# Norms of q and k on VectorE one period later in an attention layer's software pipeline

**Profile.** How to read it: one execution, slowest core, us unless ns; L and a number is a source line. 1 busy time by engine, 2 the same in 40 slices (tenths; PEclk the granted TensorE clock), 3 DMA queues, 4 the chain that set the end, 5 groups by cost and what they waited for, 6 DMA issues and landing times.

```text
span 873.1 us, 19926 instructions
## 1 busy us (share of the span) xinstructions
PE 742.2 (85%) x7366; PEld 426.1 (49%) x7366; DVE 733.2 (84%) x2198; ACT 526.7 (60%) x1054; POOL 244.6 (28%) x246
## 2 busy tenths in 40 slices
PE   3755888878989888898988888988888999999998
PEld 2522544434555443355544435643355665656665
DVE  7788889998988999899899999889963688777775
ACT  2621687877667878776787887788995222121211
POOL 5510354444443545434454543100000000000000
PEclk9955899998989999899999999999999999999999
DMA  6253001023140012314001231400011101111100
GB/s 206 59 145 89 1 3 50 26 63 86 57 116 2 26 51 62 86 51 122 3 25 50 58 82 60 123 2 3 2 38 61 31 32 37 48 49 48 49 26 24
DMA packets 53627, 46.94 MB, mean 54 GB/s; under 512 B 7734, under 2 KB 47257, under 8 KB 53532
## 3 DMA queue, kind: packets, MB, share of 16 engines
q1 hardware_dynamic: 51532, 43.37, 17.7%
q10 hardware_dynamic: 2000, 2.31, 0.8%
HBM read 28.61 MB, written 16.78 MB: 52 GB/s over the span
## 4 chain that ended last, share of the span: by engine, by line
DVE 39%; PE 36%; ACT 14%; DMA 4%; issue 3%; SPq 1%; ACTq 1%; DVEq 0%; POOL 0%; POOLq 0%
DVE maxj L877 11%; ACT probs L762 10%; DVE mfull L881 9%; PE sc L1333 7%; PE ov L1419 6%; PE mx L1474 4%; PE mx L1198 4%; DVE picked L1119 4%; PE sc L1250 3%; PE mx L1223 3%; PE mx L1333 2%; DMA xin<-in_L_attn_x_dram 2%; DVE xnT L1025 2%; PE sc L1245 2%; DVE hhi L1025 2%
## 5 line engine op out<-in xcount | busy, mean ns | idle before, releaser
L762 ACT ACTIVATE probs<-sc,escale 128x512 f32<-128x512 f32 (+1 forms) x640 | 379.6, 650 | 74.5 <-PE sc L1250 64.3
L626 POOL TENSOR_TENSOR wlook<-wlook,picked 128x484 f32<-128x484 f32 x144 | 178.0, 1243 | 256.4 <-DVE picked L1119 255.9
L877 DVE CUSTOM_DVE_ANT_0 maxj<-mx,causal 128x128 bf16<-128x128 f32 (+3 forms) x512 | 219.3, 485 | 13.5 <-PE mx L1223 11.8
L881 DVE TENSOR_REDUCE mfull<-mx 128x1 f32<-128x512 f32 x256 | 162.8, 682 | 25.2 <-PE mx L1223 24.9
L1419 PE MATMUL ov<-probs,vaug 128*32 128x256 f32 (+1 forms) x2560 | 163.4, 374 | 0.0
L1223 PE MATMUL mx<-ks,qs 48*128 48x512 f16 (+3 forms) x768 | 118.7, 346 | 47.9 <-DVE mfull L881 20.5
L1250 PE MATMUL sc<-qs,ks 50*128 50x256 f16 (+1 forms) x1280 | 119.9, 266 | 28.0 <-ACT probs L762 27.3
L1419 PEld LDWEIGHTS ov<-probs,vaug 128*32 128x32 f32 x2560 | 68.0, 111 | 71.0 <-issue 43.5
L571 POOL TENSOR_TENSOR rstd<-var,minus_half 128x4 f32<-128x4 f32 (+1 forms) x12 | 15.4, 1284 | 290.7 <-DVE var L817 290.7
L716 ACT ACTIVATE probs<-sc,gate_scale 128x512 f32<-128x512 f32 x40 | 27.5, 687 | 111.9 <-PE sc L1333 81.2
L1250 PEld LDWEIGHTS sc<-qs,ks 50*128 50x128 f16 x1280 | 47.8, 96 | 85.1 <-ACT probs L762 66.2
(11 more groups left out here) (156 smaller groups left out, 1226.0 us busy)
## 6 DMA issues: line engine op xcount, KB each, us to landing
parts_scratch<-parts SPq DMA_DIRECT2D x16, 512.0 KB, 3.2
qs<-parts_scratch SPq DMA_DIRECT2D x90, 64.0 KB, 2.3
ks<-parts_scratch SPq DMA_DIRECT2D x90, 64.0 KB, 2.3
xres<-in_L_attn_x_dram SPq DMA_DIRECT2D x32, 128.0 KB, 2.2
x_scratch<-x2t SPq DMA_DIRECT2D x32, 128.0 KB, 1.7
xin<-x_scratch SPq DMA_DIRECT2D x8, 512.0 KB, 4.1
out_dram<-x2t SPq DMA_DIRECT2D x32, 128.0 KB, 1.8
xin<-in_L_attn_x_dram SPq DMA_DIRECT2D x3, 1024.0 KB, 6.8
```

Source lines behind the costliest of these rows:

```text
L626: nc.gpsimd.tensor_tensor(w, w, picked[:, step % 2, 0:LW], ALU.add).then_inc(picked_free, 1)
L762: nc.scalar.activation(probs[:, u % NPROBS, par * HP:(par + 1) * HP, 0:w], sc_bank(u, par)[:, :, 0:w], ACT.Exp, scale=escale[:, 0:1]).then ...
L877: last = nc.vector.tensor_tensor_reduce(out=maxj[:, k, col:col + w], in0=src, in1=causal[:, BANK - w:], scale=1.0, scalar=LEAST, op0=ALU.a ...
L881: last = nc.vector.reduce_max(mfull[:, at], src, AX_X)
```

**Starting point.**

| what | value |
|---|---|
| time, median of 3 runs | 868.4 us |
| the profiled execution's own time | 874.92 us |
| its span in the profile | 873.1 us |
| PE busy | 742.2 us (85%) |
| DVE busy | 733.2 us (84%) |
| ACT busy | 526.7 us (60%) |
| POOL busy | 244.6 us (28%) |
| chain that ended last, by engine | DVE 39%, PE 36%, ACT 14%, DMA 4%, issue 3% |
| granted PE clock, mean | 0.957 |

**Reference program.**

```python
x = x + attn(layernorm(x));  x = x + ffn(layernorm(x))

# attn
qkv = x @ w_qkv + b_qkv
q, k, v = split(qkv)
q, k = rmsnorm(q, q_ln_w), rmsnorm(k, k_ln_w)     # over all 256 columns
scores = einsum("bhqd,bhkd->bhqk", q, k) / 4      # causal
out = softmax(scores) @ v
return out @ w_out + b_out

# ffn
return lin(silu(lin(x, lut[gate_idx])) * lin(x, lut[up_idx]), lut[down_idx])
```

**Change tried.** R of tile t stood in period 4 + 2t + 2, which is even, and now stands in period 4 + 2t + 3, which is odd. The periods of X, QK and T are as before. On DVE, R still comes behind the fills and jobs of its period and ahead of the layer norm of the next rows and of the lookup. So between R and T, which stands in period 4 + 2t + 4, there was a whole period, and now T is in the period that follows R directly. Eight tiles in each of three bodies are moved; the eight tiles of the first sequence, before the first body, are not. POOL's roots stay with the QK job.

```diff
--- before.py
+++ after.py
@@ -177,7 +177,7 @@
                     jobs[p].append(("CC", g, qc))
         if nxt:
             for t in range(RT):
-                for p, kind in ((0, "X"), (1, "QK"), (2, "R"), (4, "T")):
+                for p, kind in ((0, "X"), (1, "QK"), (3, "R"), (4, "T")):
                     jobs[FIRST_X + 2 * t + p].append((kind, t))
         p0 = NP - NPER
         for p, job in [(3, ("OT", 0)), (4, ("OP", 0)), (5, ("OP", 1)), (5, ("OT", 1)), (6, ("OP", 2)), (7, ("OP", 3)),
```

**Effect.** Change in run time: +0.41%.

The kernel became slower: 872.19 us median (869.78 to 876.66, 17 runs) against 868.71 us (866.23 to 872.78, 17 runs), a ratio of 1.0041 with a 95% interval of 1.0025 to 1.0057. I had predicted 865.0 us. One execution each of two later kernels, of 1352 and 1031 us against some 870 us, was disturbed: no ratio uses it, but the medians given for these two, 869.62 and 872.78 us, count it (without it 869.51 and 872.69 us). The profiled execution of the changed kernel took 873.73 us with a span of 871.9 us and a mean granted TensorE clock of 0.965; that of before took 874.92 us at 0.957. The two spans cannot be compared as they are, because the clock fell to 1.2 GHz at other places and for another time in each. So I compare period by period, only where the granted clock is 1.00 in both.

A forecast was written before the change was run, and what follows sets the result against it. No engine alone was taken to set the pace: VectorE, nearly always busy, ScalarE's exponentials and TensorE share the chain of waits. Half of 6.6 us, 3.3 us, was taken as gain, giving 865.0 us, range 857.5 to 871.5 us.

The forecast's parts named there:

- The step that failed: Idle VectorE time behind odd periods, 0.27 us a tile, takes up moved norms: 6.6 us for 24, half taken, 3.3 us.
- The term that I put at nothing: Maxima behind the moved norm start about 0.6 us later, their banks come free later; small new waits, most hidden.
- That odd periods leave VectorE some slack: VectorE falls behind in even periods and catches up, sometimes idling, in odd ones, which are long for TensorE and ScalarE.
- The tighter link to the transposes: At 310.74 us the norm would run ahead of the layer norm, ending near 311.5, just before transposes at 311.70.
- The way to the other side: Norm ends after TensorE reaches T in most tiles; late maxima delay second fills 0.3 us in 24 tiles: 873 us.

**Why the prediction was wrong.**

I had forecast 865.0 us, with a gain of 3.3 us; the change cost 3.5 us, 0.41% (0.25% to 0.57%), and 872.19 us is 0.7 us above the end of my range. (A period is one step of the software pipeline, 40 for each sequence. A fill is a product of scores that TensorE makes for a coming group; VectorE takes its row maxima, and two pairs of fills come in a period.)

**The main cause.** The norms of q and k now stand behind an idle place of VectorE that they can't fill. An odd period holds the projection: TensorE runs six long products ahead of the second pair of fills. VectorE, freed of the norms in the even period, comes to that fill sooner and waits for it (0.46 us in period 13, where it had not waited before, 0.79 in place of 0.43 us in period 17), and the norms come only behind it, right ahead of the first maxima of the next, even period. There TensorE needs PSUM banks that those maxima free. In period 14 these maxima start 0.49 us later, TensorE's transposes of the next rows wait 0.44 us for them where they had not waited, and the period is 3.85 us in place of 3.35 us; periods 17 and 19 are together 0.25 us longer. That is nearly all of 0.79 us in a body, 2.4 us in three. It was shown by runs: with the norms of tiles 3 and 5 alone put back, periods 14 and 19 have their old lengths and the kernel takes 869.4 us against 867.65 us before, which can't be told apart (ratio 1.0000 to 1.0037); with those two alone moved it takes 872.8 us against 868.16 us, as much as with all eight moved; with the norm of tile 3 alone put back, 869.6 us against 868.16 us. And with all eight in their new periods, but ahead of the second fills, period 14 was 3.30 us and period 19 was 4.98 us.

**The step that failed** is the one that turned idle time into gain, 3.3 us where nothing was gained. I had found 1.37 us of idle time behind five odd periods and taken it as room for the norms (6.6 us for 24 tiles, half of it on the chain). Two of the three holes did close, of 0.35 and 0.28 us, and no period became shorter for it: periods 8 and 16 took 3.53 and 3.29 us with and without the change, and the first wait of TensorE in each was for ScalarE's exponentials (0.73 and 0.92 us), not for VectorE. The largest, 1.15 us, stayed at 1.15 us in the first body. The reason is that such a hole stands behind the old place of the norm and behind the new one. Moving work from one place ahead of a hole to another place ahead of it can't fill it; the hole shrinks only by idle time that opens between the two places. What I did not ask was what VectorE would do with the time set free in the even period. It can't hand it on where its next work is tied to TensorE: of the 0.66 us that a norm takes in VectorE's queue, 0.36 to 0.56 us turned into new idle time inside periods 7, 13, 15 and 17 of the first body. In period 11 none opened, and the 1.15 us behind it stayed.

**The term that I put at nothing** is the other half. I had seen that the maxima behind the norm would start later and called the new waits small and mostly hidden. They are the loss: 0.50 us in period 14 and 0.20 us in period 19.

**That odd periods leave VectorE some slack** was right for some of them (it idled 0.47 us in period 17 of the kernel before, and none in period 19) and wrong as a use of it. The slack lies ahead of the second fills of the period, while the norms were put behind them. With the norms ahead of them period 14 was even 0.05 us shorter than before the change. (That kernel took 875.6 us all the same, for a reason of its own, given in the last part.)

**The tighter link to the transposes** was judged rightly. The forecast was that the norm would end just before the transposes at the one place I looked at: there it ended at 311.46 us and they started at 311.74 us. The maxima behind it started 0.25 us later in their period (1.64 in place of 1.39 us), not 0.6 us, since the hole ahead of them had closed. In period 22 TensorE does wait 0.98 us for the norm, and the period is 0.72 us longer, but the next one is 0.69 us shorter: its second fill had waited 0.72 us for VectorE before the change and does not now.

**The way to the other side** that I named, at 873 us, came in one of its two halves. Late maxima did hold up TensorE. But the norm did not end after TensorE reached the transposes in most tiles: it did so in one tile of eight, in period 22. And that the time is near is luck, for I had spread the cost as 0.3 us over 24 tiles; it is 0.50 and 0.25 us at two places of a body. Why just these two have no slack was not tested by itself: period 14 has the extra job of dividing the attention output, and periods 18 and 19 a run of maxima. The measured 0.41% falls in what I called within 0.5%, at a chance of 0.40; but I gave gains 0.42 and losses beyond that 0.18, because I set the gain by an average over places that differ.

**A part of the size is not the schedule's.** At equal mean granted clock the changed kernel is 2.6 to 3.0 us slower. Its mean clock is 0.9636 against 0.9652 to 0.9669 in three sets of runs of the kernel before, and 0.001 of mean clock goes with 0.59 us, which is more than enough for the rest of the 3.5 us. Whether the change causes the lower clock is not shown; medians of the unchanged kernel's own sets differ by 0.25%.

**What to carry to other kernels.**

Before moving work on an in-order engine from a busy stretch to a slack one, find where in the slack stretch the idle time stands. Work put ahead of it can use it. If the work is put behind it, that idle time can grow by what was set free at the old place, and what stands behind starts later by as much (0.46 us of new idle time here, 0.49 us of delay). Count such a move place by place, with what each later step waits for; two of eight places carried nearly the whole loss here. Where the clock wanders, compare periods at the same granted clock; two medians of one and the same kernel, of 12 and 23 executions, differed by 0.25%.

**What the runs showed of the hardware.**

An instruction of VectorE that reads and writes SBUF can be held by one of GpSimd. With the norms ahead of the second fills of the same odd periods, the 128x256 multiplication took 1.10 to 1.12 us in six places, periods 9 and 19 of each of three bodies, against 0.345 us, and each time it ended about 0.15 us behind the end of a GpSimd instruction, the 128x484 addition of the table lookup, that had started before it (127.73 us behind 127.59 us in the first). That came to 0.76 us twice in a body and made the kernel slower, 875.6 us. The same shows in the prologue of the kernel before, where this instruction took 0.82 us at 41.04 us, beside a 128x688 conversion on GpSimd (40.96 to 41.72 us). Not every GpSimd instruction does it. In the changed kernel the multiplication at 145.83 us took its usual 0.34 us while GpSimd's roots, two columns wide, ran from 145.79 to 146.51 us.

The Trainium skill, in SBUF — State Buffer, section "SBUF: two separate sides", says that VectorE and GpSimd share a port pair as an exclusive lock: a VectorE instruction in a perf mode that uses both ports, or a GpSimd instruction, whichever starts first, holds it for its whole length while the other is blocked. At the six places the trace agrees: GpSimd's addition started first, and the held instruction ends a fixed 0.15 us behind it. No run here shows in which mode the multiplication ran, and the roots, which had started 0.04 us ahead of it, did not block it.

The second thing is how alike the periods are: in two executions of the kernel before and one of the changed kernel, the periods at the full clock that the change doesn't touch repeat to 0.03 us, so that a change of 0.5 us in a program of 870 us is read from one trace, while 0.4% in the medians was hardly more than the 0.25% between two sets of runs of one kernel. Only periods 3, 29, 31 and 33 and those with the clock at 1.2 GHz differ from one execution to the next; what moves those four was not followed up.
